# Moving the last low-part subtractions to VectorE and reordering the hand-over between two attention layers

## The diff under test

Quads 116 to 127 get their low part from VectorE (same subtraction, counted in a new semaphore) instead of GpSimd, and so does the last block's `nl_l`. SyncE issues the weights of layer two first, then blocks 4 and 5 of x1, the last x, and blocks 0 to 3 of x1; the norm's columns wait for blocks 4 and 5 alone, and the first use of the others waits for the rest. ScalarE copies the weights ahead of the last residual part and the last high copy of layer one. The matmuls that follow the last output, only to keep TensorE going, are 7 instead of 16. In layer two's first chunk VectorE takes the maxima of k before it finishes `bc`, and it centres `wo` behind the maxima of the second chunk.

```diff
--- before.py
+++ after.py
@@ -56,9 +56,9 @@
         self.consts = ctx.enter_context(nc.semaphore("consts"))
         self.stats = ctx.enter_context(nc.semaphore("stats"))
         self.scored = ctx.enter_context(nc.semaphore("scored"))
+        self.x1_first = ctx.enter_context(nc.semaphore("x1_first"))
         self.x1_loaded = ctx.enter_context(nc.semaphore("x1_loaded"))
         self.x1_stored = ctx.enter_context(nc.semaphore("x1_stored"))
-        self.ring_free = ctx.enter_context(nc.semaphore("ring_free"))
 
     def chunk_stats(self, dve, c, x):
 
@@ -109,6 +109,7 @@
                (("g", 5), ("g", 6)), (("g", 7),))
     EARLY_LOW = 5
     KEPT = 6
+    DVE_LOW_FROM = CELLS - 12
     STAGED = 5
     AGAIN = NCK - 2 - STAGED
 
@@ -198,6 +199,7 @@
         self.cell_sent = [sem(f"cell_sent{r}") for r in range(self.RING)]
         self.ph_ready = sem("ph_ready")
         self.pl_ready = sem("pl_ready")
+        self.pl_late = sem("pl_late")
         self.ph_used = sem("ph_used")
         self.pv_done = sem("pv_done")
         self.sums = sem("sums")
@@ -221,6 +223,12 @@
         slot = 2 * u % self.SLOTS
         return self.pT[:, slot:slot + 2, :, at, :].rearrange("p t a ... -> p (t a) ...")
 
+    def low_done(self, m):
+
+        if m < self.DVE_LOW_FROM:
+            return self.pl_ready, m + 1
+        return self.pl_late, m - self.DVE_LOW_FROM + 1
+
     def cell(self, n):
         return self.cells[:, n % self.RING, :]
 
@@ -248,7 +256,7 @@
         return self.xr[:] if b < self.KEPT else xs[:, :, tokens(b)]
 
 
-    def sync(self, sp, x_v, wth, wph, wg, wout, par, th_d, x1_d, xs):
+    def sync(self, sp, x_v, wth, wph, wg, wout, par, th_d, x1_d, xs, load_weights):
         sh = self.sh
         for c in range(NCK):
             sp.dma_start(self.x_raw(c), x_v[:, :, tokens(c)]).then_inc(self.x_piece[c], 16)
@@ -308,13 +316,19 @@
             b, at = divmod(n - self.FETCH_AT, BLOCK)
             if at == 0 and 0 <= b < self.KEPT:
                 fetch_x(b + 1)
+        def load_x1(b):
+            sp.dma_start(xs[:, :, tokens(b)], x1_d[b]).then_inc(sh.x1_loaded if b < 4 else sh.x1_first, 16)
+
         for n in range(CELLS - self.RING, CELLS):
             sp.wait_ge(*self.sent(n))
-        sp.wait_ge(sh.scored, CELLS).then_inc(sh.ring_free, 1)
+        sp.wait_ge(sh.scored, CELLS)
+        load_weights()
         sp.wait_ge(sh.x1_stored, 16 * self.KEPT)
-        for b in range(self.KEPT):
-            sp.dma_start(xs[:, :, tokens(b)], x1_d[b]).then_inc(sh.x1_loaded, 16)
+        load_x1(4)
+        load_x1(5)
         fetch_x(NCK - 1)
+        for b in range(4):
+            load_x1(b)
 
 
     def pool(self, pool):
@@ -366,12 +380,11 @@
                 ins = pool.tensor_tensor(p, p.bitcast(F32), high.bitcast(F32), ALU.subtract)
             ins.then_inc(self.pl_ready, 1)
 
-        for m in range(CELLS):
+        for m in range(self.DVE_LOW_FROM):
             prob_low(m)
             b, at = divmod(m - (self.NL_AT - self.LEAD), BLOCK)
             if at == 0 and 0 <= b < NCK - 1:
                 out_low(b)
-        out_low(NCK - 1)
 
 
     def pe(self, pe):
@@ -463,7 +476,7 @@
 
         def weigh_low(m):
             u, j = divmod(m, UNIT_QUADS)
-            pe.wait_ge(self.pl_ready, m + 1)
+            pe.wait_ge(*self.low_done(m))
             for i in range(QUAD):
                 kt = j * QUAD + i
                 ins = pe.matmul(psO[:, u % 2, 0:UNIT], self.gT_h[:, kt, :], self.turned(u, kt),
@@ -534,10 +547,10 @@
             if at == 0 and 0 <= b < NCK - 1:
                 output(b)
         output(NCK - 1)
-        keep_clock(pe, psO[:, 0, 0:P], sh.grp[:], sh.ident[:], 16)
-
-
-    def act(self, act):
+        keep_clock(pe, psO[:, 0, 0:P], sh.grp[:], sh.ident[:], 7)
+
+
+    def act(self, act, weights_high):
         sh = self.sh
 
         def exp(n):
@@ -590,7 +603,7 @@
                     act.wait_ge(*self.sent(n))
             if m >= 2:
                 act.wait_ge(self.ph_used, m - 1)
-                act.wait_ge(self.pl_ready, m - 1)
+                act.wait_ge(*self.low_done(m - 2))
             at = slice(j * QUAD, (j + 1) * QUAD)
             if self.over_end(u):
                 for t in range(2):
@@ -662,6 +675,7 @@
             b, at = divmod(s - self.AFFINE_AT, BLOCK)
             if at == 0 and 0 <= b < NCK - 1:
                 residual_part(b)
+        weights_high()
         residual_part(NCK - 1)
         out_high(NCK - 1)
 
@@ -809,6 +823,18 @@
             else:
                 ins = tt(self.rb[:, u % 2, :], psO[:, u % 2, 0:UNIT], self.rb[:, u % 2, :], ALU.mult)
             ins.then_inc(self.weighed, 1)
+
+        def prob_low(m):
+            u, j = divmod(m, UNIT_QUADS)
+            dve.wait_ge(self.ph_ready, m + 1)
+            p = self.turned(u, slice(j * QUAD, (j + 1) * QUAD))
+            high = self.ph[:, m % 2, :, :].rearrange("p k (a q) -> p a k q", q=QB)
+            tt(p, p.bitcast(F32), high.bitcast(F32), ALU.subtract).then_inc(self.pl_late, 1)
+
+        def last_out_low():
+            dve.wait_ge(self.nlh_ready, NCK)
+            dve.wait_ge(self.nll_ready, NCK - 1)
+            tt(self.nl_l[:], self.rb[:], self.nl_h[:].bitcast(F32), ALU.subtract).then_inc(self.nll_ready, 1)
 
         def residual(b, k):
             if k == 0:
@@ -852,7 +878,10 @@
                     residual(b, at)
                 if at == KT:
                     x1_stats(b)
+            if self.DVE_LOW_FROM <= s - self.HIGH_LAG < CELLS:
+                prob_low(s - self.HIGH_LAG)
         weigh(UNITS - 1)
+        last_out_low()
         for k in range(KT):
             residual(NCK - 1, k)
         x1_stats(NCK - 1)
@@ -993,10 +1022,13 @@
         return self.turns.index(use)
 
 
-    def sync(self, sp, wqkv, wout, y_v):
-        sp.wait_ge(self.sh.ring_free, 1)
+    def load_weights(self, sp, wqkv, wout):
+
         sp.dma_start(self.wf[:], wqkv.rearrange("(k p) o -> p k o", p=P)).then_inc(self.w_loaded, 16)
         sp.dma_start(self.wo[:], wout.rearrange("(k p) o -> p k o", p=P)).then_inc(self.w_loaded, 16)
+
+
+    def sync(self, sp, y_v):
         for i, (at, n) in enumerate(self.PIECES):
             sp.wait_ge(self.y_ready, i + 1)
             sp.dma_start(y_v[:, :, at:at + n], self.xs[:, :, at:at + n]).then_inc(self.y_stored, 16)
@@ -1203,13 +1235,17 @@
         var(n - 1)
 
 
-    def act(self, act):
-        sh, ps = self.sh, self.ps
+    def weights_high(self, act):
+
         act.wait_ge(self.w_loaded, 32)
         for k in range(KT):
             act.activation(self.wh[:, k, 0:C], self.wf[:, k, 0:C], ACT.Copy)
             act.activation(self.wh[:, k, C:2 * C], self.wf[:, k, 2 * C:3 * C], ACT.Copy)
             act.activation(self.wh[:, k, 2 * C:3 * C], self.wf[:, k, C:2 * C], ACT.Copy).then_inc(self.wh_ready, 1)
+
+
+    def act(self, act):
+        sh, ps = self.sh, self.ps
 
         def t_high(i):
             act.wait_ge(self.t_normed, i + 2)
@@ -1342,7 +1378,7 @@
                 dve.wait_ge(self.step, count[0])
 
             dve.wait_ge(sh.stats, 2 * NCK)
-            dve.wait_ge(sh.x1_loaded, 16 * NonlocalLayer.KEPT)
+            dve.wait_ge(sh.x1_first, 32)
             for k in range(KT):
                 ins = dve.bn_aggr(sh.mv[:, k, :], sh.bst[:, k, :, :])
             link(ins)
@@ -1367,6 +1403,8 @@
 
         def t_norm(i):
             dve.wait_ge(self.tl_ready, self.split(i - 1, 1))
+            if i == self.NOQ:
+                dve.wait_ge(sh.x1_loaded, 64)
             for k in range(KT):
                 ins = ts_(self.tf[:, k, :], self.xs[:, k, tokens(self.ORDER[i])], self.ab[:, 0, k:k + 1],
                           self.ab[:, 1, k:k + 1], ALU.mult, ALU.add)
@@ -1462,24 +1500,31 @@
 
         norm_columns()
         t_first()
-        t_norm(1)
-        dve.wait_ge(self.bc_ready, 1)
-        ts_(self.bc[:], sh.pr[:, C_BOUT:C_BOUT + KT], self.bsum[:], None, ALU.subtract).then_inc(self.bc_ready, 1)
-
-        dve.wait_ge(self.w_loaded, 32)
-        dve.tensor_reduce(self.wsum[:, 0, :], self.wo[:], AX.X, ALU.add).then_inc(self.wo_step, 1)
-        dve.wait_ge(self.wo_step, 1)
-        ts_(self.wsum[:, 1, :], self.wsum[:, 0, :], -1.0 / C, None, ALU.mult).then_inc(self.wo_step, 1)
-        dve.wait_ge(self.wo_step, 2)
-        for k in range(KT):
-            ins = ts_(self.wo[:, k, :], self.wo[:, k, :], self.wsum[:, 1, k:k + 1], None, ALU.add)
-        ins.then_inc(self.wo_step, 1)
+
+        def centre_wo():
+
+            dve.wait_ge(self.w_loaded, 32)
+            dve.tensor_reduce(self.wsum[:, 0, :], self.wo[:], AX.X, ALU.add).then_inc(self.wo_step, 1)
+            dve.wait_ge(self.wo_step, 1)
+            ts_(self.wsum[:, 1, :], self.wsum[:, 0, :], -1.0 / C, None, ALU.mult).then_inc(self.wo_step, 1)
+            dve.wait_ge(self.wo_step, 2)
+            for k in range(KT):
+                ins = ts_(self.wo[:, k, :], self.wo[:, k, :], self.wsum[:, 1, k:k + 1], None, ALU.add)
+            ins.then_inc(self.wo_step, 1)
 
```

(15 more changed lines are left out.)

## What the kernel has to compute

```python
# layer 0
x = x + L0(gn(x))
def L0(xf):                       # xf: N, C, L
    gate = sigmoid(mean * cfc[:, 0] + std * cfc[:, 1])      # one number per channel
    s = xf * gate
    theta, phi, g = (einsum('oc,ncl->nol', w, s) + b for w, b in ...)   # 128 channels each
    attn = softmax(einsum('nci,ncj->nij', theta, phi), axis=-1)         # 4096 x 4096
    nl = einsum('ncj,nij->nci', g, attn)
    return s + einsum('oc,ncl->nol', out_w, nl) + out_b
# layer 1
x = x + L1(gn(x))
def L1(x):                        # 8 heads of 32
    q, k, v = split(w_qkv @ x)
    q = softmax(q, over the 32 channels) * scale;  k = softmax(k, over tokens);  v = v / n
    y = w_out @ (context(k, v) applied to q) + b_out
    return (y - mean_c(y)) * rsqrt(var_c(y) + 1e-5) * g
```

## The kernel as it stood

| what | value |
|---|---|
| median of 3 runs | 595.94 us (595.89 to 610.1) |
| the profiled execution | 594.96 us, span of its slowest core 593.2 us |
| busy share PE / DVE / ACT / POOL | 92% / 78% / 67% / 63% |
| low part of a quad on GpSimd (L366) | 2.39 us |
| high part of a quad on ScalarE (L600) | 1.06 us |
| matmul of 256 columns in the chain at full / half clock | 0.12 / 0.21 us |
| ScalarE's six copies of the weights (L1210 to L1212) | from 472.49 us, one every 0.31 us |
| last transfer of `pT` issued | by 444.83 us |
| granted clock of TensorE, 452 to 454 us and 474 to 478 us | 0.50 |

### Its profile

How to read it: one execution, slowest core, us unless ns; L and a number is a source line. 1 busy time by engine, 2 the same in 40 slices (tenths; PEclk the granted TensorE clock), 3 DMA queues, 4 the chain that set the end, 5 groups by cost and what they waited for, 6 DMA issues and landing times.

```text
span 593.2 us, 9384 instructions; the slowest of 8 cores (589.9 to 593.2 us)
## 1 busy us (share of the span) xinstructions
PE 543.7 (92%) x3296; PEld 478.6 (81%) x3296; DVE 462.5 (78%) x744; ACT 396.0 (67%) x615; POOL 372.5 (63%) x206
## 2 busy tenths in 40 slices
PE   0677997999999999999999999999988799999994
PEld 0556886889999999999999999999977597988973
DVE  4645689999989889989989988998954075677658
ACT  4423667767877877887787787787775526556544
POOL 6430004778988888898888887898899841334110
PEclk9999999999999999999999999999998989999998
DMA  8200687899978998998887998896896500000003
GB/s 225 94 1 1 177 269 194 174 211 209 207 186 210 217 216 206 219 204 205 228 198 190 229 218 201 224 222 150 223 213 182 178 1 1 2 1 1 1 1 141
DMA packets 36207, 92.39 MB, mean 156 GB/s; under 512 B 9152, under 2 KB 10816, under 8 KB 36160
## 3 DMA queue, kind: packets, MB, share of 16 engines
q1 hardware_dynamic: 36160, 91.79, 64.3%
HBM read 16.26 MB, written 8.39 MB: 42 GB/s over the span
## 4 chain that ended last, share of the span: by engine, by line
PE 72%; DVE 9%; SPq 5%; DMA 5%; POOL 4%; ACT 2%; issue 2%; DVEq 0%; ACTq 0%
PE psA L382 8%; PE psA L386 8%; PE psO L469 8%; PE psO L458 8%; PE psA L383 8%; PE psO L460 8%; PE l_ps L1073 5%; POOL pT L366 4%; SPq L276 3%; PE l_ps L1063 3%; PE l_ps L1116 2%; DMA cells<-in_x 2%; DVE cells L783 2%; DMA pT<-cells 2%; DVE cells L773 1%
## 5 line engine op out<-in xcount | busy, mean ns | idle before, releaser
L366 POOL TENSOR_TENSOR pT<-pT,ph 128x1024 fp32r<-128x1024 f32 x104 | 249.2, 2409 | 104.0 <-ACT ph L600 103.6
L773 DVE TENSOR_SCALAR_CACHE_REDUCE cells<-psA 128x1024 f32<-128x1024 f32 x128 | 154.2, 1205 | 31.9 <-PE psA L386 25.9
L783 DVE STREAM_TRANSPOSE cells<-cells 128x1024 f32<-128x1024 f32 x128 | 158.0, 1234 | 4.0 <-ACT cells L548 4.0
L600 ACT ACTIVATE ph<-pT 128x1024 fp32r<-128x1024 f32 x104 | 110.2, 1060 | 68.2 <-PE psO L460 51.6
L548 ACT ACTIVATE cells<-cells,nm 128x1024 f32<-128x1024 f32 x128 | 145.7, 1138 | 4.7 <-DVE nm L778 4.7
L458 PE MATMUL psO<-ph,gT_h 128*128 128x256 f32 x512 | 129.1, 285 | 3.6 <-ACT ph L600 3.6
L460 PE MATMUL psO<-ph,gT_l 128*128 128x256 f32 x512 | 127.6, 281 | 0.0
L382 PE MATMUL psA<-phi_h,th 128*128 128x512 f32 x256 | 102.3, 400 | 9.7 <-DVE phi_l L740 4.7
L458 PEld LDWEIGHTS psO<-ph,gT_h 128*128 128x128 f32 x512 | 97.0, 189 | 10.0 <-ACT ph L600 5.5
L386 PE MATMUL psA<-phi_l,th 128*128 128x512 f32 x256 | 101.4, 396 | 0.0
L460 PEld LDWEIGHTS psO<-ph,gT_l 128*128 128x128 f32 x512 | 96.9, 189 | 5.0
(11 more groups left out here) (189 smaller groups left out, 802.3 us busy)
## 6 DMA issues: line engine op xcount, KB each, us to landing
pT<-cells SPq DMA_DIRECT2D x512, 128.0 KB, 3.3
cells<-in_x SPq DMA_DIRECT2D x8, 512.0 KB, 10.4
xr<-in_x SPq DMA_DIRECT2D x8, 512.0 KB, 5.5
th_d<-th_out SPq DMA_DIRECT2D x6, 512.0 KB, 3.5
th<-th_d SPq DMA_DIRECT2D x6, 512.0 KB, 5.9
x_d<-xr SPq DMA_DIRECT2D x6, 512.0 KB, 3.2
l_xs<-x_d SPq DMA_DIRECT2D x6, 512.0 KB, 9.0
out_y<-l_xs SPq DMA_DIRECT2D x3, 512.0 KB, 3.1
```

What stands on the lines that cost most here:

```text
L366: ins = pool.tensor_tensor(p, p.bitcast(F32), high.bitcast(F32), ALU.subtract)
L600: ins = act.activation(self.ph[:, m % 2, :, :].rearrange("p k (a q) -> p a k q", q=QB), self.turned(u, at).bitcast(F32), ACT.Copy)
L773: ts_(self.cell(n), self.score_tile(n), 1.0, None, ALU.mult, ALU.max, accum_out=self.mx[:, r % 2, c:c + 1]).then_inc(self.evaced, 1)
L783: dve.transpose(self.cell(n), self.cell(n)).then_inc(self.flipped, 1)
```

## Measured

The edit saved 0.89% of the run time.

The changed kernel took 591.33 us against 595.94 us (medians of five runs each), a ratio of 0.9911 with a 95% interval of 0.9886 to 0.9936: faster by 0.9%. Its profiled execution took 590.61 us; its cores span 580.5 to 588.9 us, where before they lay within 589.9 to 593.2 us.

What follows compares the result with a forecast made beforehand. GpSimd's subtractions, 2.36 us a quad against TensorE's 1.43 us, were taken to pace the end of layer one. Terms 3.7 + 0.6 - 1.8 + 1.5 + 2 + 1.3 = 7.3 us, say 7.2, gave 588.7 us, range 584.8 to 592.5.

Steps and rivals of the forecast that it cites:

- twelve quads moved, but only the last eight pay: End of layer one: last unit waits for transfers until 449.84 us, so quads before it only end earlier; full saving unavailable.
- The half microsecond that was allowed for the subtraction ahead of the last flip: Before the last unit: VectorE's subtraction, waiting for a running GpSimd instruction, may make the last cell leave up to 0.5 us late.
- The last low group: Last unit of layer one: eight quads of 1.43 us on TensorE, ending near 467.8 instead of 471.5 us, 3.7 us gained.
- the output at full clock: Output matmuls at full instead of half clock (a low group 0.76 instead of 0.48 us) give about 1.5 us.
- The shorter clock keeping: Behind the last output: shortening the clock-keeping matmuls, 5.06 us before, frees 2 us of waiting.
- The weight copies ahead of the high copy: End of layer one on ScalarE: weight copies now stand ahead of the last high copy and cost about 1.8 us.
- The low part on VectorE: Behind the last low group: the last low part, subtracted by VectorE, gives 0.6 us.
- Layer two's order: Start of layer two: the exponential no longer waits 3.26 us behind the centring; TensorE gains only 1.3 us of that.
- The strongest way to end slower: Longer idling and short clock keeping leave TensorE at half clock through last unit and first chunk, centring delays later chunks: about 597 us.

## Looking back

### Why the prediction was right, and where its steps were off

The forecast was 588.7 us, a gain of 7.2 us, with 584.8 to 592.5 us as the range. Measured were 591.33 us, a gain of 4.6 us. Direction and range held; the sum was too high by 2.6 us. That the median lay in the range was luck in part: measured again on another occasion, the same kernel had a median of 601.12 us, outside it, for a reason that no step of the prediction had (below).

**The main cause.** The last unit's eight quads are no longer paced by GpSimd. From ScalarE's first high copy of the last unit to its weighing took 21.38 us before, 17.10 us after, and 21.34 us with the low parts put back on GpSimd and all else as changed (averages of the cores). With the low parts alone on VectorE it took 16.86 us, and the cores outside the pairs at a lower clock (described below; "undisturbed" cores) ended at 585.9 us on average, as early as with the whole change (586.0 us) and 5.1 us earlier than before (591.0 us). The reordered hand-over without the low parts gave 2.5 us (588.5 us), but nothing measurable on top of them; no run shows all of why the two don't add up.

**On the slowest core the terms add up to less.** From the slowest core before to the slowest one after, the span fell by 4.3 us: 3.25 us to the last weighing, a loss of 1.26 us to the last high copy, 0.53 us from there to the last residual, 1.60 us to the group sums and 0.19 us behind them. The forecast had 3.7, a loss of 1.8, 0.6 and 1.5 together, 2, and 1.3 us. Averaged over the cores of the same two executions the spans fell by 6.7 us (591.8 to 585.1 us), near the sum of the forecast; it is the slowest cores that got less.

**The step that was right: twelve quads moved, but only the last eight pay.** The prediction said that the last unit can't begin before its transfers land, so the quads ahead of it only end earlier. ScalarE's wait for those transfers grew from 2.53 to 3.84 us on average, and the unit began at 448.73 instead of 448.96 us. The half microsecond that was allowed for the subtraction ahead of the last flip is seen only between the two slowest cores (450.31 and 449.84 us), not in the average. The last low group was forecast for 467.8 us; the weighing behind it began at 468.25 instead of 471.50 us on the slowest cores, 3.25 us won where 3.7 us were expected, and 4.5 us earlier on average.

**The step that failed: the output at full clock.** The prediction counted 1.5 us for the last output's matmuls at full instead of half clock. TensorE waits for the weighed result, its high copy and its low part ahead of them, and on the slowest core they still ran mostly at 1.2 GHz (granted clock 0.58 from 470 to 474 us). From the high copy to the end of the last residual took 4.32 us there and 4.85 us before, and of that half microsecond the faster low part (0.71 us on VectorE, 1.28 us on GpSimd) is all. On five of the eight cores the clock did help: the same stretch took 3.90 to 3.98 us although their low part was no faster than before, so 0.9 us came there (core 0: granted clock 1.00 from 468 to 472 us).

**The shorter clock keeping was mis-sized at 2 us.** From the last residual to the group sums took 4.16 us before and 2.95 us after, 1.2 us (1.6 us on the slowest cores). Half of the cores then began layer two at half clock: twelve warm-up passes took 4.37 us on a core that was at 1.2 GHz and 2.70 us on one at 2.4 GHz. With sixteen of the clock-keeping matmuls as before the ratio to before was 0.9909, against 0.9911 with seven, and undisturbed cores took 584.6 us on average instead of 586.0 us. What was gained ahead of the sums was given back behind them.

**The weight copies ahead of the high copy (1.8 us lost).** The high copy followed the weighing by 0.46 us before and by 1.21 us after, on the slowest core by 1.72 us: 0.75 us lost on average and 1.26 us there, less than the estimate. On that core it was not the copies alone: ScalarE also waited 0.47 us for the last x, 7.13 us under way among four x1 blocks issued behind it, and the chain of waits goes through that transfer.

**The low part on VectorE (0.6 us).** With the low parts alone on VectorE, where GpSimd rested, the last block's subtraction took 0.69 us. In the changed kernel ScalarE copies the weights earlier, so GpSimd is at work on their low parts at that moment, and on seven of the eight cores the subtraction took 1.23 to 1.30 us, as long as on GpSimd before. Here it is in the chain of waits of core 3:

```profile
464.34 1.29 DVE nl_l L837
```

On the slowest core it began at 470.62 us and took 0.71 us. There GpSimd's next instruction was the one to be held up, 1.19 us instead of 0.73 us (two windows of its timeline):

```profile
470.05 0.73 POOL L1043 TENSOR_TENSOR l_wl<-l_wf,l_wh 128x256 fp32r<-128x256 f32 x1
...
470.73 1.19 POOL L1043 TENSOR_TENSOR l_wl<-l_wf,l_wh 128x256 fp32r<-128x256 f32 x1
```

The Trainium skill, "GPSIMD Engine Reference", section Specifications, states that GpSimd's SBUF interfaces are shared with VectorE and that VectorE's instructions with two SBUF inputs contend for them; the rows agree, with 2.72 us instead of 1.2 us for the first of the new subtractions.

**Layer two's order (1.3 us).** From the group sums to the end took 111.98 us before and 110.91 us after; with the old order put back, 111.87 us. That is 1.0 to 1.1 us between single profiles; over all executions, undisturbed cores lost only 0.5 us with the old order. The worth hangs on the clock: about 1.8 us on cores that enter layer two at full clock (core 1: 470.56 to 580.8 us, 110.2 us) and 0.3 us on cores that enter it at half clock (core 6: 477.25 to 588.9 us, 111.7 us). With ScalarE's last high copy put ahead of the residual part and the weight copies, all eight cores entered it below the full clock, and the same stretch took 112.43 us in spite of the new order.

**What no step had.** The strongest way to end slower was named as a half clock through the last unit and the first chunk. The way that showed up is another: pairs of cores at 0.81 of the clock through all of layer two. The changed kernel had such a pair in one of five executions when it was first measured and in five of six when it was measured again, where its median was 601.12 us against 594.96 us, while the kernel before had a pair below 0.97 of the clock in 5 of 30 executions whose clocks are on record. The gain of 0.9% holds for executions without it: the one of the second measurement took 590.47 us.

The part that stays open is why. It came with the low parts alone on VectorE (17 of 17 executions), with the gap ahead of the second last output filled with clock-keeping matmuls (6 of 6), with the transfers and copies in the old order (5 of 5), with the centring in the old order (3 of 4) and with the high copy first (5 of 6). With the low parts on GpSimd and all else as changed it came in one of seven, with sixteen keep-clock matmuls in none of four. The subtraction on VectorE is common to all that showed it often, but four clean executions of sixteen matmuls, which have it too, are too few to say what they did differently, and no run here separates the denser work from when the cores begin layer two. Chip and hour are mixed in as well: the first measurement's chip isn't on record, and the others were spread over three.

### What to carry to other kernels

Moving the pacing work of a stage to a faster engine pays only from the point at which its last input lands; count the operations behind that point, not those moved. Look at the spread over the cores as well as at the slowest one: here the two cores with the highest mean clock (0.993 and 0.996) ended 9 and 12 us earlier than before, and the slowest ones, which ran at half clock behind waits, 4 us. A matmul that only keeps the clock, and an instruction moved off a busy engine, must be priced with what starts behind them, and a gain of 1% must be timed more than once and on more than one chip. Two changes that each gain something alone may gain nothing together, so each is to be timed alone and on top of the other.

### What the runs showed of the hardware

A third granted clock. Beside 1.00 and 0.50, pairs of cores (0 and 1, 2 and 3, 4 and 5, or 6 and 7) were granted a steady 0.81 in layer two, with TensorE busy all the time. It first showed between about 457 and 486 us, in three runs already in the last unit of layer one, where some cores fell from 1.00 to 0.81 while TensorE was busy without a gap (the low parts alone, core 6: 1.00 from 456 to 458 us, 0.81 from 460 to 462 us); the same core had held 1.00 from 200 to 400 us, just as busy. With the gap filled, the clock was 0.81 on core 0 from 490 to 560 us, and it ended 11.5 us later than an undisturbed core (596.8 and 585.3 us). The Trainium skill, "TensorE: Matmul & The Clock Gate", section "Seeing it yourself", describes a peak-current limit of 13/16, which is 0.81, that takes a whole die once three of its cores run dense matmuls. The figure agrees with the rows. The extent doesn't: cores 6 and 7 were at 0.81 while 4 and 5, of the same die, had 1.00 in the same stretch, and with sixteen keep-clock matmuls all eight cores ran layer two with no such pair in four executions (core 4: 1.00 from 490 to 550 us). Here the measurement decides.

VectorE and GpSimd hold each other up. Tiny instructions of VectorE are hit too: two operations of one element a partition took 1.44 us while GpSimd was at work on low parts and 0.34 us without. And it goes either way: a VectorE subtraction took 1.29 instead of 0.71 us on one core, and on another GpSimd's instruction took 1.19 instead of 0.73 us.
